# One block transpose on VectorE for both heads of a query chunk, in an attention kernel with routed experts

## The chip, the cores and the metric

The kernel runs on one core of a Trainium2 chip. The metric is the device time of one execution in microseconds (us). The kernel before took 1121.62 us in the median of three runs (1121.6, 1121.62 and 1124.82).

## The reference, cut to what matters

```python
x = x + attention(layernorm(x), Wq, Wk, Wv, Wo, rel_bias)   # x: 8 sequences, 512 tokens, 128 wide
x = x + experts(layernorm(x), keys, w1, b1, w2, b2, rw, rb)  # 16 experts, each token goes to 4

# attention: 16 heads of 64
scores = einsum('bhqd,bhkd->bhqk', q, k) + bias(rel_bias)
attn = softmax(scores, axis=-1)
ctx = einsum('bhqk,bhkd->bhqd', attn, v)
```

All of it is float32. The change concerns `attn`: the last line sums over the keys, so the softmax weights, which are computed with the queries on the partitions, have to be turned so that the keys lie there.

## The kernel before, in words

The attention runs as 64 steps, one for each pair of heads `i` (0 to 7) of each sequence `b` (0 to 7); step number `n` is 8b + i. A step has four query chunks `v` of 128 queries and two heads `hh`, so eight tiles of 128 x 512 scores. Each tile goes through the engines in this order:

1. TensorE computes the scores (`scores` of the tensor block, L1334). Those of chunk 3 go into a bank that the first tile of the same step used, so they wait on `neg_rdy` for that tile.
2. VectorE adds the bias, writes the result into `prob` and takes the row extremum into `nmax` (L1040, shown as CUSTOM_DVE_ANT_0 with a short READ_ACCUMULATOR behind it, which ends with `neg_rdy`).
3. ScalarE takes the exponential with the row sum (L884).
4. VectorE takes the reciprocal of the two sums of a chunk (L1046).
5. GpSimd multiplies the two tiles of a chunk by it (`normalise_probs`, L816), one instruction for each head, each raising `norm_rdy` by one.
6. The weights are turned. For chunks 2 and 3 TensorE does it in the next step (L1348) and ScalarE copies them to `pt_e` (L890). For chunks 0 and 1 VectorE turns 32 x 32 blocks into `turned` (`turn_blocks`, L1062), SyncE writes `turned` to a scratch in HBM with four DMAs a chunk (L678), and reads it back with one DMA a chunk into `pt_d` (L686), by which the blocks come to their places.
7. In the next step TensorE multiplies the turned weights with the values: `weigh_late` (L1387) from `pt_e`, which also waits on `neg_rdy` for tile 7 of the running step (the first head of chunk 3), and `weigh_early` (L1403) from `pt_d`, which waits for the read-back.

Every engine runs its instructions in the order in which its block lists them. VectorE's order in a step (`step` of the vector block) is: scores of chunks 0 and 1, the reciprocal of chunk 0, scores of chunk 2, `turn_blocks` of chunk 0, in some steps a normalisation of tokens (`early_extras`, L392), the scores of chunk 3 with the reciprocal of chunk 1 between them, routing work (`extras`), the low parts of the next step's queries and keys (L1023, L1018), `turn_blocks` of chunk 1, the reciprocals of chunks 2 and 3 with routing work (`late_extras`), and then the next step. SyncE's order is: four writes of chunk 0, four writes of chunk 1, then the two read-backs.

GpSimd also sends the tokens of the sequence before to the experts' regions in HBM with indirect DMAs (L372, 16 a sequence). They stand between its calls of `normalise_probs` in the steps that `SCATTER_AT` names: in every step of i = 6, 7, 0 and 1 after chunks 0, 1 and 2, and in steps i = 5 and 2 after chunks 0 and 1. The first one, in step i = 5 after chunk 0, waits for the slots that VectorE computes in `extras` of that step (L453, L459). In the last sequence they stand closer (`LAST_SCATTERS`): after all four chunks of steps i = 5 and 6 and after the first of step i = 7. The two multiplications of chunk 1 are therefore behind a scatter in GpSimd's queue.

The first step (0, 0) and the last (7, 7) turn their early chunks on TensorE and copy them with `copy_first` and `copy_early`, so VectorE's transposes belong to 62 steps. After the attention the experts run in blocks of 256 tokens, from about 787 us of the span on; the change touches nothing there.

Of the kernel before, what the change touches and what calls it, by code (L numbers as in the profile page):

```python
# [29 lines left out]
P = 128  # L30
DH = 64
TC = 4
# [5 lines left out]
def layer_kernel(nc, x, wq, wk, wv, wo, rel_bias, onehot, ident, expert_no, before_tok, region, home_row, pad,  # L38
# [17 lines left out]
    TILES = 2 * TC  # L56
    CHUNKS = NPR * TILES
    VISITS = NPR * TC
    BK = P // TC
# [26 lines left out]
    with ExitStack() as ctx:  # L86
        def sb(name, shape, dt=F32, stack=ctx):
            return stack.enter_context(nc.sbuf_tensor(name, shape, dt))

        def sem(name):  # L90
            return ctx.enter_context(nc.semaphore(name))
# [56 lines left out]
        prob = shared[:, AHEAD + H * STRIP:].rearrange("p (c h s) -> p c h s", c=TC, h=2)  # L148
# [3 lines left out]
        attn = ctx.enter_context(ExitStack())  # L152
# [10 lines left out]
        nmax = sb("nmax", [P, TILES], stack=attn)  # L163
        rsum = sb("rsum", [P, TILES], stack=attn)
        rinv = sb("rinv", [P, TILES], stack=attn)
        turned = sb("turned", [P, 2, TC, TC, 2, BK], stack=attn)
        pt_d = sb("pt_d", [P, 2, TC, TC, 2, BK], stack=attn)
        pt_e = sb("pt_e", [P, 2, TC, 2 * P], stack=attn)
        ctxt = sb("ctxt", [P, S], stack=attn)


        stage = [turned[:, n].rearrange("p k j h r -> p (k j h r)") for n in range(2)]
        stage.append(pt_e[:].rearrange("p h j q -> p (h j q)")[:, 0:H * DH])
        scratch = shared[:, AHEAD + H * STRIP:]
        onehot_sb = scratch[0:NBUCKET, 0:ROLL].rearrange("p (a m) -> p a m", a=2)
# [27 lines left out]
        s_rdy, neg_rdy, exp_rdy, rinv_rdy, norm_rdy = (sem(n) for n in  # L203
                                                       ("s_rdy", "neg_rdy", "exp_rdy", "rinv_rdy", "norm_rdy"))
        t_rdy, pt_cp = sem("t_rdy"), sem("pt_cp")
        early_rdy, first_rdy = sem("early_rdy"), sem("first_rdy")
        tr_rdy, pt_wr, pt_rd = sem("tr_rdy"), [sem(f"pt_wr{v}") for v in range(2)], [sem(f"pt_rd{v}") for v in range(2)]
# [73 lines left out]
        def early_bank(v, hh):  # L281
            return (banks[5], banks[1], banks[2], banks[3])[2 * v + hh]
# [355 lines left out]
        def _(sp):  # L638
# [31 lines left out]
            def turn_weights(b, i):  # L670

                n = b * NPR + i
                for v in range(2):
                    sp.wait_ge(tr_rdy, 4 * n + 2 * v + 2)
                    if n >= 3:
                        sp.wait_ge(pt_rd[v], 16 * (n - 2))
                    for a in range(TC):
                        sp.dma_start(pt_dram[n % 2, v].rearrange("(k c) a e -> a c k e", k=TC)[a],  # L678
                                     turned[a * BK:(a + 1) * BK, v].rearrange("c k j h r -> c k (j h r)")).then_inc(pt_wr[v], 16)
                    if v == 0 and (b, i) == (LAST, NPR - 2):  # L680
                        last_experts()
                if n:
                    sp.wait_ge(c_rdy, n)
                for v in range(2):
                    sp.wait_ge(pt_wr[v], 64 * n)
                    sp.dma_start(pt_d[:, v].rearrange("p a j h r -> p (a j h r)"),  # L686
                                 pt_dram[n % 2, v].rearrange("p a e -> p (a e)")).then_inc(pt_rd[v], 16)
                    if v == 0 and (b, i) == (LAST, NPR - 2):
                        first_rows()
# [7 lines left out]
            def last_experts():  # L697

                sp.wait_ge(neg_rdy, LAST * CHUNKS + (NPR - 1) * TILES)
                while loaded[0] < NE:  # L700
                    load_expert(loaded[0])
                    loaded[0] += 1
# [61 lines left out]
            def first_rows():  # L764

                sp.wait_ge(k_rdy, NB * NPR)
                sp.wait_ge(at_rdy, 2)
                for parity in range(2):
                    sp.wait_ge(sent[parity], (LAST - 1) * SENT)
                load_at(sp, rows, row_at, 0)  # L770
                for j in range(LEAD - 1):
                    block_rows(j, j)
# [237 lines left out]
        def _(dve):  # L1010
# [37 lines left out]
            def turn_blocks(b, i, v):  # L1048

                if (b, i) == (LAST, NPR - 1):  # L1050
                    copy_early(v)
                    return
                if (b, i) == (0, 0):
                    copy_first(v)
                    return
                if later_turn(b, i):
                    dve.wait_ge(pt_wr[v], 64 * (b * NPR + i - 1))
                for hh in range(2):
                    dve.wait_ge(norm_rdy, b * CHUNKS + TILES * i + 2 * v + hh + 1)
                    if hh == 0:  # L1060
                        dve.nop(nofuse=True)
                    dve.transpose(turned[:, v, :, :, hh, :].rearrange("p k j r -> p j k r"),  # L1062
                                  prob[:, v, hh, :].rearrange("p (j k c) -> p j k c", k=TC, c=BK)).then_inc(tr_rdy, 1)

            def copy_early(v):

                n = LAST * NPR + NPR - 1
                dve.wait_ge(pt_wr[v], 64 * (n - 1))
                for hh in range(2):
                    dve.wait_ge(early_rdy, 2 * v + hh + 1)  # L1070
                    if hh == 0:
                        dve.nop(nofuse=True)
                    dve.tensor_copy(turned[:, v, :, :, hh, :].rearrange("p a j r -> p j a r"),
                                    early_bank(v, hh)[:].rearrange("p (j a r) -> p j a r", j=TC, a=TC)).then_inc(tr_rdy, 1)

            def copy_first(v):

                for hh in range(2):
                    dve.wait_ge(first_rdy, 2 * v + hh + 1)
                    if hh == 0:  # L1080
                        dve.nop(nofuse=True)
                    dve.tensor_copy(pt_d[:, v, :, :, hh, :].rearrange("p a j r -> p j a r"),
                                    first_bank(v, hh)[:].rearrange("p (j a r) -> p j a r", j=TC, a=TC)).then_inc(tr_rdy, 1)

            def later_turn(b, i):
                return b * NPR + i > 1
# [187 lines left out]
        def _(pe):  # L1274
# [115 lines left out]
            def weigh_early(b, i):  # L1390

                n = b * NPR + i
                last = n == NB * NPR - 1
                src = turned if last else pt_d
                if last or n == 0:
                    pe.wait_ge(tr_rdy, 4 * (n + 1))
                else:
                    for v in range(2):
                        pe.wait_ge(pt_rd[v], 16 * n)
                for j in range(TC):  # L1400
                    for hh in range(2):
                        col = (i % 2) * P + DH * hh
                        mm = pe.matmul(ps_a[DH * hh:DH * hh + DH, 0:2 * P], v_sb[:, i // 2 % 2, j, col:col + DH],  # L1403
                                       src[:, :, :, j, hh, :].rearrange("p v a r -> p (v a) r"),
                                       start=(j == 0), stop=(j == TC - 1))
                mm.then_inc(c_rdy, 1)

# [282 lines left out]
```

## Time and profile before

| | |
|---|---|
| device time, median of 3 runs | 1121.62 us |
| span of the profiled execution, first to last instruction | 1087.2 us |
| what lies around the span, against the median | 34.4 us |
| TensorE busy | 1056.9 us, 97% of the span |
| VectorE busy | 834.8 us, 77% |
| ScalarE busy | 839.7 us, 77% |
| GpSimd busy | 685.9 us, 63% |
| mean granted TensorE clock | 0.990 of full speed |
| block transposes on VectorE (L1062) | 248, 161.0 us busy |

The profile shows one execution. A busy time is the time in which an engine had an instruction at work, and on VectorE neighbouring instructions overlap by some hundredths of a microsecond, so the distance from one start to the next is a better price than a duration. An idle time in front of an instruction is put down to the event that ended it; "issue" stands where the profile shows no event that ended it. PEld is TensorE's loading of weights, which starts each matmul.

### The profile page before, as it was taken

The page shows a single profiled execution, that of the slowest core. Times are in us where ns is not written, and L with a number is a line of the kernel's source. Part 1 is how long each engine was busy: PE and PEld are TensorE (multiplying, and loading weights), DVE is VectorE, ACT ScalarE, POOL GpSimd, SP SyncE. Part 2 cuts the span into 40 slices and gives each one's busy share as a digit, 9 for nine tenths or more (in the row PEclk, how much of TensorE's full clock was granted, in tenths as well). Part 3 has the DMA queues.
Part 4 walks back from the last instruction along what each step waited for, and adds up shares of the span by engine and source line. Part 5 has one row for each costly group of instructions (what it writes and reads, how often), then busy time and mean ns, then how long its engine had stood idle before and what let it go on. Part 6 is the DMA issues. An engine that isn't in the chain of part 4 may idle for free.

```text
span 1087.2 us, 27487 instructions
## 1 busy us (share of the span) xinstructions
PE 1056.9 (97%) x8509; PEld 863.7 (79%) x8510; DVE 834.8 (77%) x2568; ACT 839.7 (77%) x2050; POOL 685.9 (63%) x890
## 2 busy tenths in 40 slices
PE   8999999999999999999999999999799999999993
PEld 4777777777777777777777777777599999999993
DVE  6877888888888978988898888888546444457775
ACT  5888888888888888888888888878667666777661
POOL 4654556774776568477657756665756777655553
PEclk9999999999999999999999999999999999999997
DMA  7676666776676677576757666787722623234552
GB/s 212 177 198 192 194 172 181 206 210 171 207 208 184 179 198 208 165 222 194 201 163 216 194 174 194 207 261 227 252 66 82 158 70 105 79 95 133 162 174 69
DMA packets 135344, 189.09 MB, mean 174 GB/s; under 512 B 19000, under 2 KB 108608, under 8 KB 135216
## 3 DMA queue, kind: packets, MB, share of 16 engines
q1 hardware_dynamic: 126064, 170.65, 55.5%
q0 software_dynamic: 9152, 16.88, 4.6%
q8 instruction: 63, 1.03, 0.4%
q14 instruction: 65, 0.53, 0.2%
HBM read 101.18 MB, written 88.23 MB: 174 GB/s over the span
## 4 chain that ended last, share of the span: by engine, by line
PE 80%; DMA 6%; DVE 5%; issue 4%; POOL 2%; SPq 1%; ACT 1%; DVEq 0%; POOLq 0%; ACTq 0%
PE bank L1334 14%; PE bank L1494 13%; PE bank L1403 9%; PE bank L1348 8%; PE bank L1387 8%; PE bank L1414 4%; PE bank L1481 3%; PE bank L1483 3%; PE bank L1482 3%; PE bank L1285 3%; PE bank L1287 3%; PE bank L1286 3%; DMA pt_d<-pt_dram 3%; DVE shared L1040 2%; DMA pt_dram<-turned 2%
## 5 line engine op out<-in xcount | busy, mean ns | idle before, releaser
L816 POOL TENSOR_SCALAR shared<-shared,rinv 128x512 f32<-128x512 f32 x512 | 351.8, 699 | 224.9 <-DVE rinv L1046 222.9
L884 ACT ACTIVATE shared<-shared,nmax 128x512 f32<-128x512 f32 x512 | 368.4, 733 | 75.8 <-DVE nmax L1040 75.8
L1040 DVE CUSTOM_DVE_ANT_0 shared<-bank,shared 128x512 f32<-128x512 f32 x512 | 330.1, 682 | 77.6 <-issue 33.1
L851 POOL DMA_INDIRECT y_dram<-yb,home x158 | 162.0, 1026 | 94.0 <-issue 47.6
L372 POOL DMA_INDIRECT xs_dram<-copies,slot x128 | 134.8, 1053 | 62.0 <-issue 48.9
L1062 DVE STREAM_TRANSPOSE turned<-shared 128x512 f32<-128x512 f32 x248 | 161.0, 687 | 10.7 <-issue 10.7
L890 ACT ACTIVATE pt_e<-bank 128x512 f32<-128x512 f32 x256 | 145.1, 596 | 18.0 <-PE bank L1348 17.2
L1494 PE MATMUL bank<-shared,act_h 128*128 x1264 | 154.1, 275 | 1.3 <-DVE yb L1188 0.7
L1494 PEld LDWEIGHTS bank<-shared,act_h 128*128 128x128 f32 x1264 | 148.0, 192 | 1.9 <-issue 1.9
L1348 PE MATMUL bank<-idn,shared 128*128 128x128 f32 x1024 | 136.6, 276 | 0.5 <-DVE nmax L1040 0.5
L1348 PEld LDWEIGHTS bank<-idn,shared 128*128 128x128 f32 x1024 | 112.8, 141 | 24.1 <-issue 12.7
L1387 PE MATMUL bank<-pt_e,v_sb 128*64 128x256 f32 x1024 | 124.6, 385 | 3.5 <-DVE nmax L1040 3.0
L916 ACT ACTIVATE act_h<-bank,shared 128x256 f32<-128x256 f32 x316 | 124.2, 476 | 3.4 <-PE bank L1483 3.2
L1403 PE MATMUL bank<-pt_d,v_sb 128*64 128x256 f32 x1008 | 122.7, 385 | 3.8 <-DMA pt_d<-pt_dram 3.5
L1387 PEld LDWEIGHTS bank<-pt_e,v_sb 128*64 128x64 f32 x1024 | 71.1, 136 | 49.2 <-issue 23.6
L1334 PE MATMUL bank<-k_hi,q_lo 64*128 64x512 f32 x512 | 109.1, 421 | 0.9 <-DVE q_lo L1023 0.6
L884 ACT ACTIVATION_READ_ACCUMULATOR shared<-shared,nmax 128x1 f32 x512 | 106.6, 208 | 0.0
L1403 PEld LDWEIGHTS bank<-pt_d,v_sb 128*64 128x64 f32 x1008 | 73.6, 138 | 38.3 <-issue 7.9
L1334 PE MATMUL bank<-k_hi,q_hi 64*128 64x512 f32 x512 | 101.0, 388 | 0.0
L1334 PE MATMUL bank<-k_lo,q_hi 64*128 64x512 f32 x512 | 100.9, 388 | 0.0
L1481 PE MATMUL bank<-xbt_hi,w_lo 128*128 128x256 f32 x316 | 95.6, 303 | 0.0
L1188 DVE TENSOR_TENSOR yb<-bank,shared 128x256 f32<-128x256 f32 x79 | 33.5, 424 | 79.9 <-PE bank L1494 79.9
(162 smaller groups left out, 1886.7 us busy)
## 6 DMA issues: line engine op xcount, KB each, us to landing
pt_dram<-turned SPq DMA_DIRECT2D x496, 128.0 KB
pt_d<-pt_dram SPq DMA_DIRECT2D x124, 512.0 KB
xb<-xs_dram SPq DMA_DIRECT2D x79, 129.0 KB, 2.9
shared<-in_experts SPq DMA_DIRECT2D x16, 514.0 KB
shared<-y_dram SPq DMA_DIRECT2D x32, 256.0 KB, 4.6
shared<-roll_dram SPq DMA_DIRECT2D x4, 768.0 KB, 8.2
y_dram<-yb,home POOLq DMA_INDIRECT x158
xs_dram<-pad_sb SPq DMA_DIRECT2D x17, 129.0 KB, 2.2
```

Of the source, the lines that this page charges most:

```text
L372: pool.indirect_dma_start(xs_dram, bass.IndirectOffsetOnAxis(ap=slot[:, c * TOP + k:c * TOP + k + 1], axis=0), copies[:, c, k % 2, :], Non ...
L816: pool.tensor_scalar(tile, tile, rinv[:, 2 * v + hh:2 * v + hh + 1], 1.0, ALU.mult, ALU.mult)\
L851: pool.indirect_dma_start(y_dram, bass.IndirectOffsetOnAxis(ap=home[:, j, c:c + 1], axis=0), yb[:, j, c, :], None, bounds_check=last_row, ...
L884: act.activation(prob[:, v, hh, :], prob[:, v, hh, :], ACT.Exp, bias=nmax[:, n:n + 1], scale=-1.0, accum_out=rsum[:, n:n + 1]).then_inc(ex ...
L890: act.activation(pt_e[:, hh, :, (v - 2) * P:(v - 1) * P], weights_bank(b, i, v, hh)[:].rearrange("p (j q) -> p j q", j=TC), ACT.Copy)\
L1040: dve.tensor_tensor_reduce(prob[:, v, hh, :], score_bank(v, hh)[:], strips[:, 2 * i + hh, v * P:v * P + S], -1.0, BIG, ALU.add, ALU.min, n ...
L1062: dve.transpose(turned[:, v, :, :, hh, :].rearrange("p k j r -> p j k r"), prob[:, v, hh, :].rearrange("p (j k c) -> p j k c", k=TC, c=BK) ...
L1334: mm = pe.matmul(score_bank(v, hh)[:], q[rows, i % 2, v * P:(v + 1) * P], k[rows, i % 2, :], start=(m == 0), stop=(m == 2))
L1348: mm = pe.transpose(weights_bank(b, i, v, hh)[:, j * P:(j + 1) * P], prob[:, v, hh, j * P:(j + 1) * P], idn[:])
L1387: pe.matmul(ps_a[DH * hh:DH * hh + DH, 2 * P:4 * P], v_sb[:, i // 2 % 2, j, col:col + DH], pt_e[:, hh, j, :], start=(j == 0), stop=(j == T ...
L1403: mm = pe.matmul(ps_a[DH * hh:DH * hh + DH, 0:2 * P], v_sb[:, i // 2 % 2, j, col:col + DH], src[:, :, :, j, hh, :].rearrange("p v a r -> p ...
L1494: mm = pe.matmul(ps_y[:, c * D:(c + 1) * D], act_h[:, q % 2, f, c * P:(c + 1) * P], params[:, bass.ds(w + (W2 + f * D), D)], start=(f == 0 ...
```

## The change

The two instructions of `turn_blocks` for a chunk, one for each head, become one of twice the length. It waits for both heads' normalised weights and raises `tr_rdy` by two. The buffers `turned` and `pt_d` keep their size and change their inner order from quarter, chunk of keys, head, row to quarter, head, chunk of keys, row; all that reads or writes them follows. The DMAs keep their number, their sizes and their contiguous pieces of 256 elements (1 KB).

```diff
-        turned = sb("turned", [P, 2, TC, TC, 2, BK], stack=attn)
-        pt_d = sb("pt_d", [P, 2, TC, TC, 2, BK], stack=attn)
+        turned = sb("turned", [P, 2, TC, 2, TC, BK], stack=attn)
+        pt_d = sb("pt_d", [P, 2, TC, 2, TC, BK], stack=attn)
...
-                                     turned[a * BK:(a + 1) * BK, v].rearrange("c k j h r -> c k (j h r)")).then_inc(pt_wr[v], 16)
+                                     turned[a * BK:(a + 1) * BK, v].rearrange("c k h j r -> c k (h j r)")).then_inc(pt_wr[v], 16)
...
-                for hh in range(2):
-                    dve.wait_ge(norm_rdy, b * CHUNKS + TILES * i + 2 * v + hh + 1)
-                    if hh == 0:
-                        dve.nop(nofuse=True)
-                    dve.transpose(turned[:, v, :, :, hh, :].rearrange("p k j r -> p j k r"),
-                                  prob[:, v, hh, :].rearrange("p (j k c) -> p j k c", k=TC, c=BK)).then_inc(tr_rdy, 1)
+                dve.wait_ge(norm_rdy, b * CHUNKS + TILES * i + 2 * v + 2)
+                dve.nop(nofuse=True)
+                dve.transpose(turned[:, v].rearrange("p k h j r -> p (h j) k r"),
+                              prob[:, v].rearrange("p h (j k c) -> p (h j) k c", k=TC, c=BK)).then_inc(tr_rdy, 2)
...
-                    dve.tensor_copy(turned[:, v, :, :, hh, :].rearrange("p a j r -> p j a r"),
+                    dve.tensor_copy(turned[:, v, :, hh].rearrange("p a j r -> p j a r"),
...
-                                       src[:, :, :, j, hh, :].rearrange("p v a r -> p (v a) r"),
+                                       src[:, :, :, hh, j, :].rearrange("p v a r -> p (v a) r"),
```

## Rows read from the trace of the kernel before

**Rows 1.** The page: busy time of each engine.
```profile
PE 1056.9 (97%) x8509; PEld 863.7 (79%) x8510; DVE 834.8 (77%) x2568; ACT 839.7 (77%) x2050; POOL 685.9 (63%) x890
```
**Rows 2.** Busy time by stretch: the whole attention, and two stretches in its last steps.
```profile
core 0: us, PE busy (x) PEld busy (x) DVE busy (x) ACT busy (x) POOL busy (x), PEclk, DMA share, GB/s
14.00:770.00 756.00, 749.08 (x5926) 569.98 (x5928) 645.62 (x2027) 627.55 (x1531) 480.60 (x669) 1.00 0.70 198
...
783.06:786.60 3.54, 3.54 (x16) 2.08 (x16) 0.02 (x1) 0.00 (x0) 3.07 (x4) 0.52 0.30 94
762.80:765.00 2.20, 0.75 (x5) 0.29 (x5) 2.12 (x6) 2.20 (x6) 1.73 (x2) 1.00 0.96 304
```
**Rows 3.** Waits over the span: waiting line <- releaser: us, times, longest.
```profile
POOL shared L816 <- DVE rinv L1046: 222.9, 149, 4.5
...
DVE turned L1062 <- issue: 10.7, 8, 2.0
...
PE bank L1403 <- DMA pt_d<-pt_dram: 3.5, 5, 1.7
```
**Rows 4.** Groups by shape on VectorE: xcount | busy us, mean ns | idle before.
```profile
L1062 DVE STREAM_TRANSPOSE turned<-shared 128x512 f32<-128x512 f32 x248 | 161.0, 687 | 10.7 <-issue 10.7
...
L1170 DVE TENSOR_TENSOR xbt_lo<-bank,xbt_hi 128x256 fp32r<-128x256 f32 x79 | 33.5, 424 | 29.0 <-ACT xbt_hi L904 20.5 <-issue 2.3
```
**Rows 5.** Order of time, VectorE, step 25 (b=3, i=1): start, us, [idle before].
```profile
315.52 1.30 DVE L1062 STREAM_TRANSPOSE turned<-shared 128x512 f32<-128x512 f32 x2
316.75 0.66 DVE L1040 CUSTOM_DVE_ANT_0 shared<-bank,shared 128x512 f32<-128x512 f32 x1
317.33 0.09 DVE L1040 DVE_READ_ACCUMULATOR2_ANT nmax<- 128x1 f32 x1
...
318.89 0.69 DVE L1023 TENSOR_TENSOR q_lo<-bank,q_hi 128x512 fp32r<-128x512 f32 x1 [0.80 <-ACT q_hi L873]
```
**Rows 6.** Order of time, GpSimd, the same step.
```profile
313.31 2.72 POOL L816 TENSOR_SCALAR shared<-shared,rinv 128x512 f32<-128x512 f32 x4
```
**Rows 7.** Order of time, TensorE, the same step.
```profile
317.99 0.65 PE L1387 MATMUL bank<-pt_e,v_sb 128*64 128x256 f32 x4
```
**Rows 8.** Order of time, GpSimd, end of step 45 (b=5, i=5), then step 46.
```profile
561.03 1.37 POOL L816 TENSOR_SCALAR shared<-shared,rinv 128x512 f32<-128x512 f32 x2
...
566.54 1.36 POOL L816 TENSOR_SCALAR shared<-shared,rinv 128x512 f32<-128x512 f32 x2
```
**Rows 9.** Order of time, VectorE, the same steps.
```profile
561.83 1.32 DVE L1062 STREAM_TRANSPOSE turned<-shared 128x512 f32<-128x512 f32 x2 [1.22 <-issue]
563.07 0.12 DVE L1046 RECIPROCAL rinv<-rsum 128x2 f32<-128x2 f32 x1
...
563.44 0.69 DVE L1040 CUSTOM_DVE_ANT_0 shared<-bank,shared 128x512 f32<-128x512 f32 x1
...
567.59 1.30 DVE L1062 STREAM_TRANSPOSE turned<-shared 128x512 f32<-128x512 f32 x2
```
**Rows 10.** Order of time, TensorE's weight loads, step 46, chunk 3 of the scores.
```profile
564.20 0.19 PEld L1334 LDWEIGHTS bank<-k_hi,q_lo 64*128 64x128 f32 x2 [0.34 <-DVE nmax L1040]
```
**Rows 11.** Order of time, VectorE, end of step 13 (b=1, i=5).
```profile
178.98 1.31 DVE L1062 STREAM_TRANSPOSE turned<-shared 128x512 f32<-128x512 f32 x2 [1.40 <-issue]
```
**Rows 12.** Order of time, TensorE's weight loads, step 14, chunk 3 of the scores.
```profile
181.35 0.18 PEld L1334 LDWEIGHTS bank<-k_hi,q_lo 64*128 64x128 f32 x2 [0.51 <-DVE nmax L1040]
```
**Rows 13.** Order of time, GpSimd, step 62 (b=7, i=6).
```profile
762.10 1.37 POOL L816 TENSOR_SCALAR shared<-shared,rinv 128x512 f32<-128x512 f32 x2
```
**Rows 14.** Order of time, VectorE, the same step.
```profile
762.88 1.33 DVE L1062 STREAM_TRANSPOSE turned<-shared 128x512 f32<-128x512 f32 x2 [1.96 <-issue]
764.13 0.65 DVE L1040 CUSTOM_DVE_ANT_0 shared<-bank,shared 128x512 f32<-128x512 f32 x1
764.72 0.08 DVE L1040 DVE_READ_ACCUMULATOR2_ANT nmax<- 128x1 f32 x1
```
**Rows 15.** Order of time, TensorE, the same step.
```profile
764.95 0.65 PE L1387 MATMUL bank<-pt_e,v_sb 128*64 128x256 f32 x4 [1.45 <-DVE nmax L1040]
```

More of the change, by code:

```diff
@@ L165, in layer_kernel @@
         rinv = sb("rinv", [P, TILES], stack=attn)
-        turned = sb("turned", [P, 2, TC, TC, 2, BK], stack=attn)
-        pt_d = sb("pt_d", [P, 2, TC, TC, 2, BK], stack=attn)
+        turned = sb("turned", [P, 2, TC, 2, TC, BK], stack=attn)
+        pt_d = sb("pt_d", [P, 2, TC, 2, TC, BK], stack=attn)
         pt_e = sb("pt_e", [P, 2, TC, 2 * P], stack=attn)
         ctxt = sb("ctxt", [P, S], stack=attn)
-        stage = [turned[:, n].rearrange("p k j h r -> p (k j h r)") for n in range(2)]
+        stage = [turned[:, n].rearrange("p k h j r -> p (k h j r)") for n in range(2)]
         stage.append(pt_e[:].rearrange("p h j q -> p (h j q)")[:, 0:H * DH])
@@ L685, in turn_weights @@
                     sp.wait_ge(pt_wr[v], 64 * n)
-                    sp.dma_start(pt_d[:, v].rearrange("p a j h r -> p (a j h r)"),
+                    sp.dma_start(pt_d[:, v].rearrange("p a h j r -> p (a h j r)"),
                                  pt_dram[n % 2, v].rearrange("p a e -> p (a e)")).then_inc(pt_rd[v], 16)
@@ L1081, in copy_first @@
                         dve.nop(nofuse=True)
-                    dve.tensor_copy(pt_d[:, v, :, :, hh, :].rearrange("p a j r -> p j a r"),
+                    dve.tensor_copy(pt_d[:, v, :, hh].rearrange("p a j r -> p j a r"),
                                     first_bank(v, hh)[:].rearrange("p (j a r) -> p j a r", j=TC, a=TC)).then_inc(tr_rdy, 1)
```

## The prediction

> **What bounds the kernel now.** I read the busy times first, then the busy times by stretch, then the waits, and last the order of time on each engine around the changed instruction. TensorE is busy for 97% of the span, VectorE for 77% [rows 1]. In the attention (14 to 770 us) TensorE is at work for 749.08 of 756.00 us [rows 2]: some 7 us of that stretch are idle, and VectorE has 110 us idle there. So TensorE sets the pace, and an instruction on VectorE counts only where TensorE is waiting for it. The reader is to look for those places, and for who is late at them. The waits say that GpSimd waits 222.9 us for VectorE's reciprocals and is mostly on time, but that VectorE waits 10.7 us, eight times, in front of L1062 [rows 3]. Those eight are the steps i = 5 of sequences 1 to 7, chunk 1, and step 62, chunk 0. The table puts them down to "issue"; the order of time shows the true releaser: in step 45 GpSimd's pair of multiplications starts at 561.03 and takes 1.37 [rows 8], so the first one ends near 561.73, and the transpose starts 0.1 later, at 561.83, after 1.22 us of idling [rows 9]. In step 62 the first multiplication ends near 762.79 and the transpose starts at 762.88 [rows 13, 14].
>
> **What is removed and added.** In 62 steps each of two chunks loses its two instructions of 512 elements and gets one of 1024: 124 instead of 248. Two of them now take 1.23 us from the first start to the next instruction's (315.52 to 316.75) [rows 5]. For the long one the nearest rows are a single one, 687 ns, and the step from 256 to 512 elements, 424 to 687 ns, that is 1.03 ns an element [rows 4]: 687 + 512 x 1.03 = 1214 ns, less the 70 ns by which neighbours overlap (0.687 against half of 1.23), 1.15 us. Bounds: at best it saves all that one instruction has beside its elements, 0.615 - 0.53 = 0.085, so 1.14; at worst nothing overlaps inside it and it costs two whole durations, 1.37. I take 1.15, a gain of 0.07 to 0.08 each, 124 x 0.07 = 8.7 us of VectorE's time. Nearly all of it falls into idle time of VectorE: in a common step the engine waits 0.80 us for the queries' high part right after [rows 5].
>
> The VectorE page of the Trainium skill (VectorE: DVE Perf Modes, section The TRN2 errata) says that the access latency is paid once an instruction, so that one large tile is cheaper than several small ones; by its formula of (N + 151) cycles at 0.96 GHz, 512 elements take 691 ns, and the trace's 687 agrees. By that rule alone the change is a gain.
>
> **What is added as a wait.** The long instruction starts only when the second head is normalised. GpSimd needs 0.69 for it, so where VectorE already waits for GpSimd, the turn starts that much later than now. Queued behind it on VectorE are, in chunk 0, the scores of chunk 3; in chunk 1, two reciprocals, routing work and the next step's first scores. In most of the 124 turns the second head is done 0.1 to 2 us before the turn starts and nothing is added. It is late in three places, all of them with a scatter of tokens ahead of it in GpSimd's queue.
>
> (a) i = 5, chunk 1, in sequences 1 to 6. The second multiplication ends at 561.03 + 1.37 = 562.40 [rows 8]; the turn starts at 562.50 and VectorE is free at 563.65 instead of 563.07 [rows 9]: 0.58 later. Chunk 0 of the same step gains 0.07, and the scatter ahead of the multiplications waits for slots computed behind that chunk, so 0.51 remain. The short work and the first score tile follow without a gap (563.07 to 563.44) [rows 9], and TensorE's loads for chunk 3 already end a wait of 0.34 on that tile's nmax [rows 10]. Nothing covers it, and the trace holds a trial of it: in step 13 the turn came after 1.40 us of idling, 0.18 more than in step 45 [rows 9, 11], and TensorE's wait in step 14 was 0.51 instead of 0.34, 0.17 more [rows 10, 12]. It passes through whole. 6 x 0.51 = 3.06 us. The turn of chunk 0 in the next step adds nothing: its second head is ready at 566.54 + 1.36 + 0.1 = 568.00 [rows 8], and VectorE gets there at 567.59 + 0.51 = 568.10 [rows 9].
>
> (b) Step 62, chunk 0. The second head ends at 762.10 + 1.37 = 763.47 [rows 13]; 763.57 + 1.15 = 764.72 for VectorE's next tile instead of 764.13 [rows 14], 0.59 later. TensorE's L1387 waits 1.45 us for that tile [rows 15]: 0.59 us. The 0.51 of step 61 end in the same wait and are not counted again.
>
> (c) i = 1, chunk 0, in sequences 2 to 6, and step 1. The second head ends at 313.31 + 2.72 = 316.03 [rows 6]; 316.13 + 1.15 = 317.28 instead of 316.75, 0.53 later. The tile's nmax ends at 317.42 + 0.53 = 317.95 [rows 5]. TensorE reacted 0.15 after it in step 62 (764.80 to 764.95) [rows 14, 15], so L1387 starts at 318.10 instead of 317.99 [rows 7]: 0.11, and 6 x 0.11 = 0.66 us. The rest ends in the 0.80 idle. Without that cover it would be 0.5 a step.
>
> **What is moved.** SyncE's writes wait for both heads anyway, so in the common step they start 0.07 earlier, and in (a) and (b) as much later as TensorE is. The five waits of L1403 for the read-back, 3.5 us [rows 3], shrink by some 0.07 each: -0.4 us. The DMAs' count and pieces, the strides of L1403's reads and the copies of the first and last step change only by offsets; no row prices an offset, so the bounds are those waits gone or doubled, 3.5 us either way, and I take 0, since neither a count, a size nor a stride changes.
>
> **Sum.** 3.06 + 0.59 + 0.66 - 0.4 = 3.9 us on a span of 1087.2. What lies around it, 34.4 to the median of 1121.62, doesn't change: 1125.5 us.
>
> The Trainium skill's page on traces (Perfetto Trace Analysis, section Optimizing Scalar/DVE Operations) says of an engine that is not saturated but stalls others that breaking its instructions up may let work finish sooner; rows 8 to 12 are such a place, and joining them is the opposite. No price hangs on that sentence.
>
> **Rivals.** *The gain reaches the path.* If VectorE's 8.7 us come back at TensorE and the second head is no later than the turn, the time is 1112.9, and with a half of it 1117. For it: VectorE is the releaser in several of TensorE's waits. Against: 7 us is all TensorE idles in the attention [rows 2], part of it at the start. It decides at (a): it needs GpSimd's second multiplication done before VectorE arrives, and the rows have it 0.57 after the turn's start. Chance 0.08.
>
> *The delay is hidden.* VectorE has idle time in every step, and one wait may stand in for another: (a) to (c) come to under 1 us and the time is 1121 to 1122. For it: at i = 1 the cover is nearly enough. Against: steps 13 and 14. Chance 0.25.
>
> *More than the delay.* The long transpose costs 1.37 (its output goes in runs of 32 elements to places 256 apart, now for twice as many blocks): 0.22 more at each of the 13 places, 2.9 us, 1128.4. Or the wait in step 62 lowers TensorE's clock: after the long wait before 783 us the granted clock was 0.52 for 3.54 us, the lower of the two levels (1.2 GHz) nearly throughout, which is worth 3.54 x 0.48 = 1.7 us; in step 62 it stayed at 1.00 through 1.45 us of waiting [rows 2]. Chance 0.15.
>
> **How the numbers follow.** The forecast, 1125.5 with a range of its own of 1124.2 to 1126.8, has 0.52. The whole range goes from the hidden delay with the DMAs' gain, 1120.9, to the dear transpose, 1128.4. From no change a measurement of this kernel tells about 0.3%, so slower begins at 1125.0, inside the forecast: a third of its 0.52 lies below. Faster 0.08; same 0.25 + 0.18 = 0.43; slower 0.34 + 0.15 = 0.49.
>
> **What would show it.** 124 transposes of about 1.21 us. In steps i = 5 the idle time before them grows from 1.22 to about 1.8; TensorE's wait for nmax at chunk 3 in steps i = 6 from 0.34 to about 0.85, so that step 46 goes from 12.5 us, the distance from its first score to the next step's, to 13.0; the wait in step 62 by some 0.1 (TensorE is late itself by then). Common steps stay at 11.51. The prediction is wrong if steps i = 6 keep their length, if common steps change, or if a long transpose takes under 1.1 or over 1.3 us.

## The result and the profile after

The changed kernel takes 1126.55 us (median of 20 runs, 1121.11 to 1129.06). The kernel before takes 1123.2 us in 20 runs (1119.02 to 1125.8), the three shown ahead among them. The ratio is 1.0029, with a 95% interval of 1.0016 to 1.0041: slower by 0.3%, which is just about what can be told from no change. The forecast was 1125.5, in a range of 1120.9 to 1128.4. It added 3.9 us to a median of 1121.62; measured are 3.35 us on a median of 1123.2.

The profiled execution of the changed kernel took 1126.99 us. First its page: the busy times, and the group of the long transpose (line, engine, operation, tiles, form, count | busy us, mean ns | idle us before it and the releasers).

```profile
PE 1073.8 (95%) x8509; PEld 872.4 (78%) x8510; DVE 825.7 (73%) x2444; ACT 840.0 (75%) x2050; POOL 695.7 (62%) x890
...
L1060 DVE STREAM_TRANSPOSE turned<-shared 128x1024 f32<-128x1024 f32 x124 | 153.6, 1239 | 17.6 <-issue 17.1 <-POOL shared L816 0.5
```

The 124 long transposes are busy for 153.6 us where 248 short ones were for 161.0 [rows 4]: 7.4 us less, 0.06 each. The idle time in front of them has grown from 10.7 to 17.6 us, of which 17.1 stand under "issue". The waits over the span say the same (waiting line <- releaser: us, times, longest):

```profile
POOL shared L816 <- DVE rinv L1046: 226.6, 148, 5.2
DVE yb L1186 <- remote: 31.7, 8, 6.7
DVE turned L1060 <- issue: 17.1, 13, 2.5
PEld bank L1332 <- DVE nmax L1040: 6.0, 8, 1.0
PE bank L1401 <- DMA pt_d<-pt_dram: 2.0, 3, 1.3
```

The eight waits in front of the turn [rows 3] have become thirteen, which are the eight and those of the steps i = 1 in sequences 2 to 6. A fourteenth, of 0.5 us in step 1, is put down to GpSimd in the group above. GpSimd's own wait for the reciprocals is about where it was (222.9 before). TensorE's weight loads now wait 6.0 us for VectorE's nmax at the scores, where before they waited 3.5:

```profile
PEld bank L1334 <- DVE nmax L1040: 3.5, 10, 0.5
```

One late turn from end to end: steps 45 and 46 again, in order of time (start, us, what, [idle before <- releaser]). GpSimd, then VectorE, then TensorE's weight loads:

```profile
564.91 1.36 POOL L816 TENSOR_SCALAR shared<-shared,rinv 128x512 f32<-128x512 f32 x2
```
```profile
566.36 1.25 DVE L1060 STREAM_TRANSPOSE turned<-shared 128x1024 f32<-128x1024 f32 x1 [1.82 <-issue]
567.53 0.12 DVE L1046 RECIPROCAL rinv<-rsum 128x2 f32<-128x2 f32 x1
...
567.90 0.69 DVE L1040 CUSTOM_DVE_ANT_0 shared<-bank,shared 128x512 f32<-128x512 f32 x1
```
```profile
568.65 0.19 PEld L1332 LDWEIGHTS bank<-k_hi,q_lo 64*128 64x128 f32 x2 [0.86 <-DVE nmax L1040]
```

GpSimd's second multiplication ends at 564.91 + 1.36 = 566.27, and the turn starts 0.09 later. It has idled 1.82 us where it idled 1.22 [rows 9]. It takes 1.17 to the next instruction's start. Step 45 begins at 554.37 here and began at 550.44 before. Counted from there the turn starts at 11.99 instead of 11.39 (+0.60), the next score tile at 13.53 instead of 13.00 (+0.53), and TensorE's wait at chunk 3 is 0.86 instead of 0.34 [rows 10], +0.52.

Step 62 on GpSimd, VectorE and TensorE, and the clock through its wait (stretch, length, busy time of each engine, PEclk, DMA share, GB/s):

```profile
767.17 1.36 POOL L816 TENSOR_SCALAR shared<-shared,rinv 128x512 f32<-128x512 f32 x2
```
```profile
768.63 1.25 DVE L1060 STREAM_TRANSPOSE turned<-shared 128x1024 f32<-128x1024 f32 x1 [2.54 <-issue]
769.80 0.65 DVE L1040 CUSTOM_DVE_ANT_0 shared<-bank,shared 128x512 f32<-128x512 f32 x1
```
```profile
770.61 1.73 PE L1385 MATMUL bank<-pt_e,v_sb 128*64 128x256 f32 x14 [2.03 <-DVE nmax L1040]
```
```profile
768.40:770.60 2.20, 0.18 (x1) 0.02 (x1) 1.97 (x5) 2.20 (x6) 1.20 (x2) 1.00 0.83 288
```

TensorE waits 2.03 us instead of 1.45 [rows 15], and its granted clock stays at 1.00 (2.4 GHz) through the wait.

The third place, step 25 (it begins at 313.99, and at 310.08 before), GpSimd, VectorE and TensorE:

```profile
317.09 2.69 POOL L816 TENSOR_SCALAR shared<-shared,rinv 128x512 f32<-128x512 f32 x4
```
```profile
319.88 1.25 DVE L1060 STREAM_TRANSPOSE turned<-shared 128x1024 f32<-128x1024 f32 x1 [0.36 <-issue]
321.05 0.65 DVE L1040 CUSTOM_DVE_ANT_0 shared<-bank,shared 128x512 f32<-128x512 f32 x1
```
```profile
321.89 1.95 PE L1385 MATMUL bank<-pt_e,v_sb 128*64 128x256 f32 x16
```

The turn is 0.45 later in the step (5.89 instead of 5.44) and the next score tile 0.39 (7.06 instead of 6.67) [rows 5], but L1385 starts at 7.90 from its step's start and L1387 did at 7.91 [rows 7]: here the delay ends in time that TensorE had to spare.

Step 1 is late for another reason. GpSimd's first scatter starts at 179.1 us, in step 13; ahead of the multiplications of step 1 stand copies of bias strips (L824). GpSimd, then VectorE:

```profile
30.86 0.39 POOL L824 COPY shared<-copies 128x256 f32<-128x256 f32 x1
31.23 1.35 POOL L816 TENSOR_SCALAR shared<-shared,rinv 128x512 f32<-128x512 f32 x2
```
```profile
32.68 1.25 DVE L1060 STREAM_TRANSPOSE turned<-shared 128x1024 f32<-128x1024 f32 x1 [0.47 <-POOL shared L816]
```

A gain that was not forecast: TensorE's waits in steps i = 4 that VectorE ends. First before (steps 28 and 60), then after (step 28 only, VectorE's mask and the load that needs it):

```profile
356.32 0.10 PEld L331 LDWEIGHTS bank<-mask,before_bf 128*128 128x128 bf16 x1 [0.56 <-issue]
...
733.42 0.19 PEld L1334 LDWEIGHTS bank<-k_hi,q_lo 64*128 64x128 f32 x2 [0.30 <-DVE nmax L1040]
```
```profile
359.39 0.59 DVE L433 TENSOR_REDUCE mask<-picked 128x64 bf16<-128x256 f32 x1
```
```profile
360.09 0.10 PEld L331 LDWEIGHTS bank<-mask,before_bf 128*128 128x128 bf16 x1 [0.49 <-issue]
```

L331 waits for VectorE's routing mask (L433), which stands behind the turn of chunk 0 of its step and ends 0.11 before L331 starts; L331 waits 0.07 less. The wait of step 60 at 733.42 is gone after. Steps i = 4 of sequences 1 to 6 take 12.01 us instead of 12.08. Steps i = 3 of sequences 1 to 5 are shorter as well, 13.19 us instead of 13.25.

**The experts' part is another matter.** From the first second-layer matmul to the last matmul the profile of before shows 275.6 us, and the profile after 311.8. This is not the change: a profile of the unchanged kernel (same_again, below) has 311.7. The windows of that stretch, before and then the unchanged kernel again (columns as above):

```profile
795.28:1070.89 275.61, 274.34 (x2392) 272.48 (x2390) 163.26 (x460) 189.64 (x470) 178.28 (x177) 1.00 0.38 111
```
```profile
792.60:1104.30 311.70, 289.39 (x2392) 278.29 (x2390) 157.58 (x460) 190.03 (x470) 189.15 (x179) 0.99 0.34 98
```

TensorE is busy 15 us longer and idle 21 us longer in the second. The chain of waits after, and the waits of the unchanged kernel, put idle time of this part down to a releaser that the profile can't name:

```profile
842.53 3.61 another core or an unknown queue
...
848.00 4.25 another core or an unknown queue
...
858.17 4.32 another core or an unknown queue
```
```profile
DVE yb L1188 <- remote: 36.7, 9, 5.5
```

Every profile after the first has such waits. The first shows none, so only the attention of its profile is compared here.

### The profile page after: what moved, and what is told of

Read it like the earlier page. It is cut to its first block and busy times, and to the rows that moved or that the text cites. A ratio compares the mean times of both kernels' runs of the same rounds, so it can differ in the third digit from the quotient of the medians.

```text
span 1125.1 us, 27363 instructions
## 1 busy us (share of the span) xinstructions
PE 1073.8 (95%) x8509; PEld 872.4 (78%) x8510; DVE 825.7 (73%) x2444; ACT 840.0 (75%) x2050; POOL 695.7 (62%) x890
## 5 line engine op out<-in xcount | busy, mean ns | idle before, releaser
L851 POOL DMA_INDIRECT y_dram<-yb,home x158 | 174.0, 1102 | 114.6 <-issue 77.8
L1492 PE MATMUL bank<-shared,act_h 128*128 x1264 | 161.8, 282 | 18.2 <-DVE yb L1186 12.7
L1492 PEld LDWEIGHTS bank<-shared,act_h 128*128 128x128 f32 x1264 | 151.6, 196 | 25.6 <-issue 25.4
L1060 DVE STREAM_TRANSPOSE turned<-shared 128x1024 f32<-128x1024 f32 x124 | 153.6, 1239 | 17.6 <-issue 17.1
L890 ACT ACTIVATE pt_e<-bank 128x512 f32<-128x512 f32 x256 | 145.1, 595 | 18.0 <-PE bank L1346 17.1
L1385 PE MATMUL bank<-pt_e,v_sb 128*64 128x256 f32 x1024 | 124.6, 385 | 4.2 <-DVE nmax L1040 3.7
L1385 PEld LDWEIGHTS bank<-pt_e,v_sb 128*64 128x64 f32 x1024 | 71.3, 136 | 49.8 <-issue 24.3
L904 ACT ACTIVATE xbt_hi<-bank 128x256 fp32r<-128x256 f32 x79 | 30.3, 384 | 92.1 <-PE bank L1467 68.0
```

Source lines behind the costliest of these rows:

```text
L851: pool.indirect_dma_start(y_dram, bass.IndirectOffsetOnAxis(ap=home[:, j, c:c + 1], axis=0), yb[:, j, c, :], None, bounds_check=last_row, ...
L890: act.activation(pt_e[:, hh, :, (v - 2) * P:(v - 1) * P], weights_bank(b, i, v, hh)[:].rearrange("p (j q) -> p j q", j=TC), ACT.Copy)\
L1060: dve.transpose(turned[:, v].rearrange("p k h j r -> p (h j) k r"), prob[:, v].rearrange("p h (j k c) -> p (h j) k c", k=TC, c=BK)).then_i ...
L1385: pe.matmul(ps_a[DH * hh:DH * hh + DH, 2 * P:4 * P], v_sb[:, i // 2 % 2, j, col:col + DH], pt_e[:, hh, j, :], start=(j == 0), stop=(j == T ...
L1492: mm = pe.matmul(ps_y[:, c * D:(c + 1) * D], act_h[:, q % 2, f, c * P:(c + 1) * P], params[:, bass.ds(w + (W2 + f * D), D)], start=(f == 0 ...
```

## The experiments

Two theories. **The wait**: the cost is that a turn waits for the second head, and only behind a scatter in GpSimd's queue. Its rival, **the layout or the instruction**: the new order of the buffer, or the long transpose itself, costs time at DMAs or reads. In the table "pace" is the time from the first scores of step 1 to those of step 63 in the kernel's own profile, less TensorE's waits for the read-back; "i = 6" is the mean length of steps i = 6 in sequences 1 to 6. Both are worked out from the starts of the score matmuls. Step 0 is left out because it takes 9.6 to 12.1 us from one execution to another, the read-back waits because they come to 0 to 2.9 us, in other steps each time. Ratios are to the kernel before on the same chip, with 95% intervals. Every pace and length is from one profile. The three kernels whose pace should be that of before (before, same_again, layout_alone) differ by 1.8 us, so a difference of that size between two single paces shows nothing by itself.

| kernel | ratio of times | pace, us | i = 6, us |
|---|---|---|---|
| before | | 742.3 | 12.44 |
| same_again | 1.000 (0.9989 to 1.0012) | 744.1 | 12.49 |
| layout_alone | 1.000 (0.9987 to 1.0014) | 743.2 | 12.41 |
| after | 1.0029 (1.0016 to 1.0041) | 746.4 | 12.89 |
| change_again | 1.0021 (1.0005 to 1.0038) | 746.2 | 12.90 |
| both_waits | 1.006 (1.0042 to 1.0077) | 748.3 | 13.08 |
| wait_i5_only | one run | 746.3 | 13.02 |
| wait_i1_only | one run | 744.0 | 12.41 |
| split_i5 | 0.999 (0.9972 to 1.0009) | 742.7 | 12.60 |
| split_where_late | 0.9969 (0.9954 to 0.9984) | 741.5 | 12.47 |
| scatters_later | 0.999 (0.9973 to 1.0008) | 740.5 | 12.10 |
| scatters_later_long | 0.9995 (0.9981 to 1.0009) | 739.8 | 12.23 |
| later_and_split | 0.9999 (0.9982 to 1.0016) | 738.0 | 12.11 |
| later_split_nine | 0.9985 (0.9964 to 1.0007) | 739.5 | 12.10 |

**same_again**: the kernel before, without an edit.

> The kernel before, unchanged, as a yardstick. Theory W (what costs in the change is that the turn waits for the second head where GpSimd is late) and theory L (the new order of the buffers or the long instruction itself costs) both expect a ratio of 1.000 to itself. From the first scores of step 0 to those of step 63 it should take 754 us again (754.0 in the profile of before, 757.8 in that of after), and the steps i = 6 of sequences 2, 3 and 6 12.30 us. Open is the experts' part: from the first second-layer matmul to the last matmul it took 275.6 us in the profile of before and 311.8 in that of after. If the change has no hand in that, this profile may show a long one too.

Its median is 1124.01, and 1124.31 for before beside it. Its pace is 1.8 us from that of before: so much a pace varies by itself, while most steps keep their length to 0.02. The difference comes from the read-back waits that are taken off; with them both take 744.1 us, and so does layout_alone, while the changed kernel takes 748.2 and 746.4 in its two profiles. Its experts' part is 36 us longer: what lies behind the attention can't be compared between single executions.

**layout_alone**: the new buffer order, but two short turns with their own waits.

```diff
-dve.wait_ge(norm_rdy, b * CHUNKS + TILES * i + 2 * v + 2)
-dve.transpose(turned[:, v].rearrange("p k h j r -> p (h j) k r"),
...
+for hh in range(2):
+    dve.wait_ge(norm_rdy, b * CHUNKS + TILES * i + 2 * v + hh + 1)
+    dve.transpose(turned[:, v, :, hh].rearrange("p k j r -> p j k r"),
...
```

> The new buffer order with the old two transposes, each with its own wait. W: as before, ratio 1.000 within 0.001, 754 us from step 0 to step 63, steps i = 6 at 12.30, the wait at chunk 3 there 0.34. L with the layout as the cause: the steps are longer everywhere, a common step over 11.51, ratio about 1.003.

The ratio is 1.000, and the pace lies between those of the two profiles of the unchanged kernel; the mean of the three, 743.2, is called the old pace below. Its waits in front of the turn and at the scores are near those of before (10.7 [rows 3] and 3.5):

```profile
DVE turned L1062 <- issue: 9.9, 8, 1.4
PEld bank L1334 <- DVE nmax L1040: 3.2, 9, 0.5
```

The layout costs nothing that these runs can tell, and the rival of the buffer order falls.

**both_waits**: the kernel before, each of its two short turns waiting for both heads.

```diff
-dve.wait_ge(norm_rdy, b * CHUNKS + TILES * i + 2 * v + hh + 1)
+dve.wait_ge(norm_rdy, b * CHUNKS + TILES * i + 2 * v + 2)
```

> The old buffer order and the old two transposes, but the first of them also waits for the second head. W: slower than the change itself, since the wait is there and the 0.06 us that the long instruction saves are not: steps i = 6 at 12.30 + 0.65 = 12.95, step 62 0.65 longer than before, in all 754 + 6 x 0.65 + 0.65 = 758.6 us from step 0 to step 63, ratio about 1.004. L: as before, 754 us and 1.000.

The time rises by 0.6%, the pace by 5.1 us, where the change costs 0.3% and 3.1 us. It waits in the same places as the changed kernel:

```profile
DVE turned L1062 <- issue: 17.9, 13, 2.1
PEld bank L1334 <- DVE nmax L1040: 8.3, 10, 1.2
```

So the wait alone, without a long instruction and without the layout, makes the whole loss; the long instruction gives some of it back. The steps i = 6 grow by 0.64 on the mean, as expected (0.65). The cost was above what was expected (4.6 us and 1.004): steps i = 1 grow too, from 11.51 to 11.67, and the time rises by 6.95 us, 1.8 more than the pace; where those 1.8 lie wasn't shown.

**split_where_late**: the changed kernel, with two short turns again (those of layout_alone) at 28 places: all that were late, and the turns of chunk 0 at i = 1, 6 and 7 that stand beside them (96 turns stay long).

```diff
+if (v == 1 and i == 5 and b) or (v == 0 and (i == 1 or (i >= 6 and b))):
...
+    return
```

> The change, but with two transposes and their own waits in the steps where the second head is late (i = 5 chunk 1; i = 1 chunk 0; i = 6 and 7 chunk 0, from sequence 1 on, and step 1). The long transpose stays in the other 96. W: back to the time before, 754 us from step 0 to step 63 less at most 0.5, steps i = 6 at 12.25 to 12.30, ratio 0.999 to 1.000. L: stays at the time of the change, 757.8 and 1.003, or three quarters of the way to it, since 96 of 124 long ones are still there.

It is the one kernel whose interval lies below that of before: 1120.97 against 1124.31, ratio 0.9969, where 0.999 to 1.000 was expected. Its pace is 741.5, 1.7 us under the old; the time falls by 3.3 us, and where the other half of that lies wasn't shown. Its groups of transposes (columns as on the page):

```profile
L1068 DVE STREAM_TRANSPOSE turned<-shared 128x1024 f32<-128x1024 f32 x96 | 118.7, 1237 | 0.3
L1063 DVE STREAM_TRANSPOSE turned<-shared 128x512 f32<-128x512 f32 x56 | 36.6, 691 | 10.4 <-issue 10.4
```

The long turns wait for next to nothing (0.3 us), and the idle time in front of the short ones is that of before. Where the second head is already there, the long transpose is a gain in these 12 runs.

**wait_i5_only and wait_i1_only**: both_waits at one kind of place alone: chunk 1 of steps i = 5, or chunk 0 of steps i = 1.

```diff
+dve.wait_ge(norm_rdy, b * CHUNKS + TILES * i + 2 * v + (2 if (i, v) == (5, 1) else hh + 1))
```
```diff
+dve.wait_ge(norm_rdy, b * CHUNKS + TILES * i + 2 * v + (2 if (i, v) == (1, 0) else hh + 1))
```

> The kernel before, with the turn of chunk 1 in steps i = 5 alone waiting for both heads. W: steps i = 6 of sequences 1 to 6 at 13.0, 0.65 to 0.75 longer, all else as before (i = 1 at 11.51): with step 61 to 62, 754 to 756 + 4.5 us from step 0 to step 63. Rival: the delay needs the other late turns as well, and steps i = 6 grow by less than half of that.

> The kernel before, with the turn of chunk 0 in steps i = 1 alone waiting for both heads. W: steps i = 1 of sequences 2 to 6 at 11.67, 0.16 longer as where both waits were put everywhere, steps i = 6 as before at 12.3 to 12.5; under 1 us in all. Rival: hidden whole, 11.51.

At i = 5 alone the steps i = 6 go to 13.02, as expected, and the pace to 746.3, +3.1 where 4.5 were expected. At i = 1 alone the steps i = 1 grow from 11.51 to 11.66, five times 0.15, and the pace stays within the spread of the old (one run each). So the places differ by their cover, not by their waits: at i = 5 a wait longer by 0.6 passes through whole, at i = 1 most of it ends in the time that L1387 has to spare. In step 25 that is 0.42 us: it starts 0.57 after the tile's nmax [rows 5, 7], where 0.15 is enough [rows 14, 15].

**scatters_later and scatters_later_long**: two of each sequence's scatters are issued one place later in GpSimd's order, so that none stands ahead of the multiplications of chunk 1 at i = 5; in the kernel before, and in the changed one. In the last sequence the four scatters of step 61 become two, and two more go behind the attention.

```diff
-SCATTER_AT = [(5, 0), (5, 1)] + ...
-LAST_SCATTERS = [(i, v) for i in (5, 6) for v in range(TC)] + [(7, 0)]
+SCATTER_AT = [(5, 1), (5, 2)] + ...
+LAST_SCATTERS = [(5, 1), (5, 2)] + [(6, v) for v in range(TC)] + [(7, 0)]
```

> The kernel before with the two scatters of the steps i = 5 put one chunk later in GpSimd's queue (behind chunks 1 and 2 instead of 0 and 1; in the last sequence the four of step 61 become two, behind chunks 1 and 2, and two more go behind the attention). The multiplications of chunk 1 no longer stand behind the scatter that waits for the slots, so the idle time of 1.22 us in front of the turn of chunk 1 should go. W: VectorE is then on time at the first score tile of steps i = 6, the wait at chunk 3 there (0.34) goes, and those steps take 12.1 as in sequence 0: 6 x 0.2 = 1.2 us less, and step 62 loses up to its wait of 1.45; ratio 0.998. Rival: the scatters push GpSimd's work into the next step and the wait turns up there, ratio 1.000 or above.

> The changed kernel (long transposes, both heads awaited) with the same two scatters one chunk later. W: without the late second head at i = 5 the long transposes cost nothing there, so steps i = 6 are as short as in the kernel before with the scatters moved, within 0.1, and the time is that kernel's within 0.1% (i = 1, chunk 0, still waits: up to 0.1 a step). L, or any cost of the long instruction itself: the 3.3 us between the change and the kernel before stay between these two.

GpSimd of scatters_later in step 45, and its group of transposes:

```profile
559.78 1.37 POOL L816 TENSOR_SCALAR shared<-shared,rinv 128x512 f32<-128x512 f32 x2 [2.34 <-DVE rinv L1046]
561.97 1.11 POOL L372 DMA_INDIRECT xs_dram<-copies,slot  x1 [0.82 <-issue]
```
```profile
L1062 DVE STREAM_TRANSPOSE turned<-shared 128x512 f32<-128x512 f32 x248 | 160.9, 687 | 0.0
```

Now the multiplications come first, nothing waits in front of the turn, and steps i = 6 fall to 12.10 even with short turns. With the scatters moved the long turn costs nothing: the median is 1115.50 against 1115.12, and the pace goes from 740.5 to 739.8, where with the old scatters it went from 743.2 to 746.3 (mean of after and change_again). Only steps i = 6 still grow, by 0.13. There the second head of chunk 0 is 0.1 late, too short an idle time to be listed (scatters_later_long, step 46, GpSimd and VectorE):

```profile
565.91 1.35 POOL L816 TENSOR_SCALAR shared<-shared,rinv 128x512 f32<-128x512 f32 x2
```
```profile
567.35 1.25 DVE L1060 STREAM_TRANSPOSE turned<-shared 128x1024 f32<-128x1024 f32 x1
```

VectorE is free at 567.25, the multiplications end at 567.26. That the long turn makes steps i = 6 0.45 longer with a scatter in front and 0.13 without shows that the scatter in the queue decides at i = 5. At i = 1 no scatter was moved, and the turn waits there as in the changed kernel (0.36); that a scatter is the reason there too is read from GpSimd's order alone. Against the kernel before the gain in pace doesn't show in the times: 0.999 and 0.9995, both intervals with 1 in them. The first four expert blocks, from the first second-layer matmul of block 0 to that of block 4, take 17.1 to 17.3 us in all kernels with the old scatters, and 19.2 and 19.9 in these two, so some of it may be given back there.

**change_again**: the changed kernel, beside the kernels that follow.

> The changed kernel, unchanged, beside the next two on one chip. W and L: 1.003 to the kernel before, steps i = 6 at 12.86.

1117.75 against 1116.55 on that chip, ratio 1.0021, steps i = 6 12.90: the result holds a second time.

**split_i5**: short turns at the places of (a) and (b) alone, eight of 124.

```diff
+if (v == 1 and i == 5 and b) or (b, i, v) == (LAST, 6, 0):
...
+    return
```

> The change with two transposes in only eight of its 124 places: chunk 1 of the steps i = 5 (sequences 1 to 7) and chunk 0 of step 62. W: these eight are all that costs; steps i = 6 come down from 12.86 to 12.3 to 12.4, and the ratio to the kernel before is 0.997 to 1.000, like that of the kernel with 28 places split. Rival: the late turns of i = 1 and i = 6 carry a good part of the loss, the ratio stays above 1.001.

Steps i = 6 fall from 12.90 to 12.56 to 12.58 in five of six (the first 12.76), and not to the 12.3 to 12.4 that was expected; three of split_where_late's six take 12.22 to 12.26, the others hold further waits. The order of time in step 46 shows what is left. VectorE and TensorE's loads in split_i5:

```profile
568.75 1.25 DVE L1068 STREAM_TRANSPOSE turned<-shared 128x1024 f32<-128x1024 f32 x1 [0.31 <-issue]
569.91 1.07 DVE L392 TENSOR_SCALAR xt<-x_all,moments,rstd 128x128 f32<-128x128 f32 x4
```
```profile
571.10 0.31 PEld L1285 LDWEIGHTS bank<-idn,xt 128*128 128x128 f32 x3 [0.66 <-issue]
```

and the same in split_where_late, whose turn there is short:

```profile
564.72 1.30 DVE L1063 STREAM_TRANSPOSE turned<-shared 128x512 f32<-128x512 f32 x2
565.94 1.08 DVE L392 TENSOR_SCALAR xt<-x_all,moments,rstd 128x128 f32<-128x128 f32 x4
```
```profile
567.13 0.42 PEld L1285 LDWEIGHTS bank<-idn,xt 128*128 128x128 f32 x4 [0.33 <-issue]
```

The turn of chunk 0 at i = 6 is late too once i = 5 is mended: it idles 0.31, the next step's x tiles (L392) stand behind it, and TensorE's transposes of them wait 0.66 instead of 0.33. In the changed kernel the delay of i = 5 covers this one.

The run also tells something of step 17 (b=2, i=1), which takes 11.67 us in both profiles of the changed kernel and 11.51 here, though its turn of chunk 0 is late here too (0.37). VectorE's first score tile of that step, in the changed kernel and then in split_i5:

```profile
219.01 0.69 DVE L1040 CUSTOM_DVE_ANT_0 shared<-bank,shared 128x512 f32<-128x512 f32 x1 [1.10 <-issue]
```
```profile
216.22 0.69 DVE L1040 CUSTOM_DVE_ANT_0 shared<-bank,shared 128x512 f32<-128x512 f32 x1 [0.73 <-issue]
```

VectorE idles 0.37 longer there, well ahead of the turn, and TensorE waits for it at chunk 3's scores. So this growth isn't the late turn's; step 51 (13.42 and 13.43 in the changed kernel, 13.19 here) shows the same. What ended that idle time the profile doesn't show.

**later_and_split and later_split_nine**: the moved scatters with long turns, short ones in chunk 0 of i = 1 and 6; the second also puts the two scatters that went behind the attention back into its last step, 63.

```diff
+if v == 0 and (i == 1 or (i == 6 and b)):
...
+    return
```
```diff
+LAST_SCATTERS = [(5, 1), (5, 2)] + [(6, v) for v in range(TC)] + [(7, 0), (7, 1), (7, 2)]
```

> The two scatters one chunk later, long transposes, and two transposes with their own waits where the second head is still late (chunk 0 of i = 1, and of i = 6 from sequence 1 on). W: steps i = 6 at 12.05 to 12.10, i = 4 at 12.0, i = 1 at 11.51; from step 0 to step 63 without step 0's own start-up and without the waits for the read-back 737 us, against 738.4 with the scatters moved alone; ratio to the kernel before 0.996 to 0.998, the fastest of all. Rival: with the scatters moved there is nothing left for the long transposes to give, 0.999 as with the scatters moved alone.

> As the kernel with the scatters later and the late turns split, but the two scatters that it put behind the attention stand in step 63 again (behind chunks 1 and 2), so nine lie within the attention as before. In the three kernels with moved scatters the first four expert blocks took 18.4 to 19.9 us instead of 17.3. W, with that as the place where the gain was given back: these blocks at 17.3 again, steps i = 6 at 12.1, step 62 at 11.55, ratio 0.995 to 0.998, below 0.9999. Rival: the loss in the experts' part has another cause and the blocks stay over 18; or the two scatters delay step 63 by their 1.05 us each.

The pace of the first is the shortest of all, 738.0, 5.2 us under the old, and the time is the same, 0.9999, where 0.996 to 0.998 was expected. Its first four expert blocks take 18.4 us. In the second they take 18.0, where 17.3 was expected, and the ratio is 0.9985, with 1 in its interval. The 1.1 us more of the blocks in the first may be a part of where the gain went; the rest can't be seen, since one block range of the experts (12 to 28) alone takes 74 to 79 us from one profile with such waits to another. Why the first blocks stay above 17.3, and what makes the experts' waits, wasn't settled by these runs.

## Why the prediction was right

The forecast's mechanism is shown: a joined turn waits for the later head, that head is late at places where GpSimd has other work ahead of it, and TensorE pays at the next score tile. At i = 5 that work is a scatter, as forecast. The sum came out near partly by luck, because terms were off both ways, and its base, the median of 1121.62, was 1.6 us under that of 20 runs. Measured sizes are means of the two profiles of the changed kernel less means of the three with the old pace (before, same_again, layout_alone):

| term | forecast, us | measured, us |
|---|---|---|
| (a) steps i = 6, sequences 1 to 6 | +3.06 | 77.36 - 74.66 = +2.7 |
| (b) steps 61 and 62 | +0.59 | 25.92 - 25.14 = +0.8 |
| (c) steps i = 1, with step 1 | +0.66 | +0.1 (step 1; step 17 grows by 0.16 ahead of its turn, the others by 0, but for one in one profile) |
| steps i = 4 | 0 | 95.64 - 96.47 = -0.8 |
| read-back waits | -0.4 | not to be told: 1.8 and 0 us in two profiles of the unchanged kernel, 1.8 and 0.2 of the changed |
| pace, without those | +4.3 | 746.3 - 743.2 = +3.1 |

The measured terms come to 2.8; the other 0.3 lie in other steps and within the spread.

- **The long transpose**: forecast 1214 ns and 1.15 to the next start, measured 1239 ns and 1.16 to 1.17. It saves 0.06 each, 7.4 us in all instead of 8.7.
- **(a)** The chain of delays in step 46 is the forecast's to 0.02 us (0.86 at chunk 3 against "about 0.85"; idle 1.82 against "about 1.8"). A step without another wait grows from 12.30 (seven of 18 in the three old profiles) to 12.86 (ten of 12 after), by 0.56. The sum is smaller, since the other steps of the unchanged kernel hold a wait that the delay now covers: in before's step 46 (12.5 us) L1403's loads waited 0.43, after they don't, and the step takes 12.86, not the 13.0 of the forecast.
- **(b)** The wait of step 62 was forecast to grow by 0.1 and grew by 0.58. Step 61 passes on less than was thought; the two steps together cost 0.2 more than forecast. Step 62 alone (12.39 to 13.68 in unchanged or layout-only kernels) is no measure.
- **(c)** The step of the forecast that failed is the time of the second head: it took the multiplications to end where they did, 5.95 into the step, but they come with VectorE's reciprocals, which are earlier now, and end at 319.78 - 313.99 = 5.79. So the next tile is 0.39 later instead of 0.53, and the 0.42 that L1387 has to spare cover it wholly in sequences 2 to 6. The forecast also read step 1 wrongly: no scatter is ahead there, but a copy (L824).
- **That nothing of the gain reaches the path** was wrong by 0.8 us: in steps i = 4 TensorE waits for VectorE (0.56 at L331, and 0.39 and 0.30 at chunk 3's scores in steps 4 and 60), and the forecast read only the waits that the second head makes longer, not those that a faster VectorE makes shorter. The 0.06 us of each of five steps i = 3 belong here too.
- **"The turn of chunk 0 in the next step adds nothing"** holds only behind (a), as split_i5 shows: without (a) it costs about 0.3 us a step (12.56 against the 12.22 to 12.26 of split_where_late).
- **"What lies around it, 34.4"** was mistaken. About 1.9 us lie around a span (1126.99 less 1125.1); the other 32.5 are about what the experts' part takes longer in every other profile, with waits that the profiled execution of before didn't have. It changed nothing in the sum, since only a difference was added to the median.
- **The range's lower end**, 1120.9, doesn't follow from its own terms: the hidden delay with -0.4 for the read-backs gives 1121.62 - 0.4 = 1121.2.
- **The clock** stayed at 1.00 through the longer wait of step 62, so that rival fell; the rival of the dear transpose fell with 1239 ns.
- The other rival, that the gain reaches the path, needs the second head ready, and that is what scatters_later_long and split_where_late make: then the pace gains 0.7 and 1.7 us, both within the spread of single paces (the time of split_where_late by 3.3), not the 8.7 (measured 7.4) that VectorE is spared: most of that is idle time of VectorE, as forecast.

The Trainium skill's rule on splitting instructions that stall other engines (Perfetto Trace Analysis, section Optimizing Scalar/DVE Operations) agrees with split_where_late (0.9969); its rule that one large tile is cheaper (VectorE: DVE Perf Modes, section The TRN2 errata) agrees in kind: the durations shrink by 2 x 0.687 - 1.239 = 0.135 us, of which 0.06 are left from start to start, since neighbours overlap. By that rule alone the change would be a gain; the wait that made it a loss is no part of it.

## What to carry to other kernels

Before two instructions are joined, look at when each one's input is ready: the join starts with the later input, and its price is the gap between them at the few places where the producer is late, not the average. Join where both inputs are there (here 96 of 124 places) and leave the rest apart; that gave 0.3% in 12 runs where joining all cost 0.3%. And walk an engine's speed-up through the waits that it ends as well as through those that it lengthens.

## What the runs showed that was not expected

- The same kernel's experts' part took 275.6 us in one profiled execution and 311.7 in another, with waits of up to 7 us on a releaser that the profile doesn't name; a single profile of that part says little about a change of under 3%.
- The attention's first step took 9.93 and 11.98 us in two executions of the same kernel.
- GpSimd's second multiplication and the late turn that waits for it were 0.09 to 0.1 us apart each time (566.27 to 566.36, 768.53 to 768.63), and the profile calls that wait "issue", not GpSimd, but for the one in step 1.
- Moving two scatters a sequence shortened the pace by 2.7 us, with the long turns by up to 5.2, and the whole kernel by nothing that these runs can tell.
